# Regrouped K/V projections inside the attention loop, and three input buffers in the first layer norm

### Which function is being tuned?

```python
q = (x @ w_q.T).reshape(B, S, H, Hd)      # k, v alike; here x is layernorm(x)
scores = jnp.einsum('bqhd,bkhd->bhqk', q, k) * scale
p = jax.nn.softmax(scores, axis=-1)
o = jnp.einsum('bhqk,bkhd->bqhd', p, v).reshape(B, S, D) @ w_o.T
...
x = x + _layernorm(attn(_layernorm(x)))
x = x + _layernorm(ffn(_layernorm(x)))    # ffn: (silu(x @ wg.T) * (x @ wu.T)) @ wd.T
```

### What was edited?

In stage A the input has three buffers in place of two, the statistics of layer norms rotate over four sets of columns in place of two, and the transposes run two chunks behind the normalization in place of one. In the attention loop a round issues all four score steps first and then two groups of the next head's K (rounds 0 and 1) or V (rounds 2 and 3); before, a round had one K group between its second and third score step, and all four V groups came after the last PV round. The transposes of V now stand ahead of the column-sum matmul. The last layer norm waits chunk by chunk for the copies that it reads.

```diff
--- before.py
+++ after.py
@@ -124,7 +124,7 @@
     dWD = [C("dWDa"), C("dWDb")]
     dOC = C("dOC")
     dAC = [C("dAC0"), C("dAC1"), C("dAC2")]
-    dXA = [C("dXA0"), C("dXA1")]
+    dXA = [C("dXA0"), C("dXA1"), C("dXA2")]
     dXO = [C("dXO0"), C("dXO1")]
     dSP = [C("dSP0"), C("dSP1")]
     tTR = C("tTR")
@@ -184,7 +184,7 @@
     site_par = [0]
 
     def ln_site(src_v, src_s, dump, vwaits, swaits, psum_src=False):
-        par = site_par[0] % 2
+        par = site_par[0] % 4
         site_par[0] += 1
         SUM, M, M2, VE, SD, RS, SQ = range(7)
         for c, v in vwaits:
@@ -209,7 +209,7 @@
                                                  ALU.mult, ALU.subtract), (vI, 1))
         w("s", vI, vI.n)
         op("s", lambda e: e.activation(stat(par, SD), stat(par, VE), AF.Sqrt,
-                                       bias=Fv(ST + 16, [(1, 1)])), (sSd, 1))
+                                       bias=Fv(ST + 40, [(1, 1)])), (sSd, 1))
         w("v", sSd, sSd.n)
         op("v", lambda e: e.reciprocal(stat(par, RS), stat(par, SD)), (vI, 1))
         return par, M, RS
@@ -217,14 +217,14 @@
     op("g", lambda e: e.dma_start(Bv(IDENT, [(1, 128)]), idn[:, :]), (dM, 16))
     op("g", lambda e: e.dma_start(Bv(ONESC, [(1, 128)]), onc[:, :]), (dM, 16))
     op("g", lambda e: e.dma_start(Bv(ONESR, [(1, 128)], parts=1), onr[:, :]), (dM, 16))
-    op("g", lambda e: e.dma_start(Fv(ST + 16, [(1, 2)]), cst[:, :],
+    op("g", lambda e: e.dma_start(Fv(ST + 40, [(1, 2)]), cst[:, :],
                                   allow_slow_non_contiguous=True), (dM, 16))
     w("s", dM, 64)
 
     def a_stage1(tc):
-        slot = tc % 2
-        if tc >= 2:
-            w("y", vXA, tc - 1)
+        slot = tc % 3
+        if tc >= 3:
+            w("y", vXA, tc - 2)
         op("y", lambda e, slot=slot, tc=tc: e.dma_start(
             Fv(XS0 + slot * 2048, [(1, 2048)]),
             xb[tc * 128:(tc + 1) * 128, :]), (dXA[slot], 16))
@@ -232,8 +232,8 @@
         par, M, RS = ln_site(
             src_v=xs_v, src_s=xs_v,
             dump=lambda: Pv(2048, [(1, 2048)]),
-            vwaits=[(dXA[slot], 16 * (tc // 2 + 1))],
-            swaits=[(dXA[slot], 16 * (tc // 2 + 1))])
+            vwaits=[(dXA[slot], 16 * (tc // 3 + 1))],
+            swaits=[(dXA[slot], 16 * (tc // 3 + 1))])
         w("v", vI, vI.n)
         op("v", lambda e, par=par, M=M, RS=RS: e.tensor_scalar(
             stat(par, 7), stat(par, M),
@@ -242,7 +242,7 @@
         if tc >= 2:
             w("s", tTR, tc - 1)
         op("s", lambda e, slot=slot, par=par, RS=RS: e.activation(
-            Bv(OFM + slot * 2048, [(1, 2048)]),
+            Bv(OFM + (tc % 2) * 2048, [(1, 2048)]),
             Fv(XS0 + slot * 2048, [(1, 2048)]),
             AF.Identity, bias=stat(par, 7), scale=stat(par, RS)), (vXA, 1))
 
@@ -266,9 +266,11 @@
             Pv(0, [(128, 16), (1, 128)])), (vA, 1))
 
     a_stage1(0)
-    for tc in range(1, NTC):
+    a_stage1(1)
+    for tc in range(2, NTC):
         a_stage1(tc)
-        a_stage2(tc - 1)
+        a_stage2(tc - 2)
+    a_stage2(NTC - 2)
     a_stage2(NTC - 1)
 
     marks["A"] = {e: len(l) for e, l in ops.items()}
@@ -423,7 +425,7 @@
             op("s", lambda e, tc=tc, pair=pair: e.activation(
                 Bv(PTR + (tc % 4) * 1024, [(1, 1024)]),
                 Pv(pair * 1024, [(1, 1024)]),
-                AF.Exp, bias=Fv(ST + 17, [(1, 1)]), scale=QK), (sE, 1))
+                AF.Exp, bias=Fv(ST + 41, [(1, 1)]), scale=QK), (sE, 1))
 
         def emit_pv_round(r, h=h):
             w("t", sE, 16 * h + 4 * (r + 1))
@@ -477,19 +479,26 @@
             emit_scores_tc(4 * r + 1)
             if r >= 1:
                 emit_pv_round(r - 1)
-            if h + 1 < H:
-                emit_kv_group("K", h + 1, r)
-                emit_kv_evac("K", h + 1, r)
             emit_scores_tc(4 * r + 2)
             emit_scores_tc(4 * r + 3)
+            if h + 1 < H:
+                if r < 2:
+                    emit_kv_group("K", h + 1, 2 * r)
+                    emit_kv_evac("K", h + 1, 2 * r)
+                    emit_kv_group("K", h + 1, 2 * r + 1)
+                    emit_kv_evac("K", h + 1, 2 * r + 1)
+                else:
+                    emit_kv_group("V", h + 1, 2 * (r - 2))
+                    emit_kv_evac("V", h + 1, 2 * (r - 2))
+                    emit_kv_group("V", h + 1, 2 * (r - 2) + 1)
+                    emit_kv_evac("V", h + 1, 2 * (r - 2) + 1)
             emit_tree_round(r)
         emit_pv_round(3)
-        if h + 1 < H:
-            for g in range(4):
-                emit_kv_group("V", h + 1, g)
-                emit_kv_evac("V", h + 1, g)
         if h + 2 < H:
             emit_wkv(h + 2)
+        if h + 1 < H:
+            emit_vt(h + 1)
+            emit_vt_copies(h + 1)
         w("t", vsm, 4 * h + 4)
         if h + 1 < H:
             w("t", kv_evac[("V", h + 1, 3)])
@@ -500,9 +509,6 @@
                 Bv(ONESC, [(1, 128)]),
                 Bv(RB + half * 512, [(1, 512)]),
                 start=True, stop=True), ride)
-        if h + 1 < H:
-            emit_vt(h + 1)
-            emit_vt_copies(h + 1)
         w("v", tRB, h + 1)
         if h >= 1:
             w("v", vO, h)
@@ -716,8 +722,12 @@
 
     for qc in range(NQC):
         fr_v = (lambda qc=qc: Bv(OFM + qc * 2048, [(1, 2048)]))
-        vw = [(sFe, 16), (vFe, 16)] if qc == 0 else []
-        sw = [(vFe, 16), (sFe, 16), (tF, 64)] if qc == 0 else []
+        if qc < 4:
+            vw = [(sFe, 12 + qc + 1), (vFe, 12)]
+            sw = [(sFe, 12 + qc + 1), (vFe, 12), (tF, 64)]
+        else:
+            vw = [(vFe, 12 + qc - 4 + 1), (sFe, 16)]
+            sw = [(vFe, 12 + qc - 4 + 1), (sFe, 16), (tF, 64)]
         par, M, RS = ln_site(
             src_v=fr_v, src_s=fr_v,
             dump=lambda: Bv(WDA, [(1, 2048)]),
```

### Where does the old version spend its time?

One profiled execution on the slowest core, in us unless ns is written; L12 is line 12 of the kernel. 1 busy time (PEld: TensorE's weight loads), 2 busy tenths in 40 slices (PEclk: granted clock), 3 DMA queues, 4 the chain that ended last, 5 costly groups with the idle time before them and its releaser, 6 DMA issues.

```text
span 2871.9 us, 26751 instructions; the slowest of 8 cores (2862.3 to 2871.9 us)
## 1 busy us (share of the span) xinstructions
PE 2387.1 (83%) x10912; PEld 1062.1 (37%) x10912; DVE 648.1 (23%) x672; ACT 565.4 (20%) x621; POOL 157.7 (5%) x269
## 2 busy tenths in 40 slices
PE   2599777677777777778699999999999999999960
PEld 1344333233333323233344444444444444444420
DVE  6501332333333233345700010000100000000022
ACT  5412333333333333322110000000000000000011
POOL 0000000000000000000000000000000001111100
PEclk9999999989999988888799999999999999999985
DMA  5442010100011110343344444444444444545488
GB/s 169 132 75 43 15 23 15 23 15 15 15 18 20 17 21 8 57 90 117 81 74 80 75 76 79 74 79 75 75 79 74 75 71 68 80 69 79 68 128 148
DMA packets 67622, 186.33 MB, mean 65 GB/s; under 512 B 4912, under 2 KB 37680, under 8 KB 62256
## 3 DMA queue, kind: packets, MB, share of 16 engines
q0 software_dynamic: 64048, 159.47, 33.4%
q1 hardware_dynamic: 3456, 25.17, 2.8%
HBM read 302.12 MB, written 25.17 MB: 114 GB/s over the span
## 4 chain that ended last, share of the span: by engine, by line
PE 73%; DVE 10%; ACT 5%; DMA 5%; issue 4%; another core or an unknown queue 2%; ACTq 0%; DVEq 0%; POOL 0%; POOLq 0%; SPq 0%
PE ps L344 17%; PE ps L637 15%; PE ps L649 15%; PE ps L696 15%; PE ps L436 4%; PE ps L299 4%; DVE afp L509 4%; ACT abf L423 3%; DMA x2s<-afp 2%; DVE afp L192 2%; PE ps L414 1%; DMA out<-afp 1%; ACT abf L361 1%; DVE abf L386 1%
## 5 line engine op out<-in xcount | busy, mean ns | idle before, releaser
L344 PE MATMUL ps<-abf 128*128 128x512 bf16 x2048 | 491.3, 400 | 83.5 <-DVE afp L509 82.2
L696 PE MATMUL ps<-abf 128*128 128x512 bf16 x2048 | 449.9, 383 | 14.8 <-DVE abf L708 8.2
L637 PE MATMUL ps<-abf 128*128 128x512 bf16 x2048 | 454.8, 380 | 3.2 <-DVE abf L617 3.2
L649 PE MATMUL ps<-abf 128*128 128x512 bf16 x2048 | 452.5, 379 | 0.0
L344 PEld LDWEIGHTS ps<-abf 128*128 128x128 bf16 x2048 | 208.9, 103 | 360.0 <-issue 145.9
L423 ACT ACTIVATE abf<-ps,afp 128x1024 bf16<-128x1024 f32 x256 | 272.6, 1111 | 204.7 <-DVE abf L465 92.8
L696 PEld LDWEIGHTS ps<-abf 128*128 128x128 bf16 x2048 | 201.2, 99 | 263.5 <-issue 28.4
L637 PEld LDWEIGHTS ps<-abf 128*128 128x128 bf16 x2048 | 200.7, 98 | 246.8 <-issue 6.4
L649 PEld LDWEIGHTS ps<-abf 128*128 128x128 bf16 x2048 | 200.6, 98 | 241.4
L665 DVE TENSOR_TENSOR abf<-afp,ps 128x1024 bf16<-128x1024 f32 x64 | 78.2, 1221 | 809.9 <-PE ps L649 809.9
L414 PE MATMUL ps<-abf 128*128 128x512 bf16 x512 | 144.6, 383 | 98.7 <-ACT abf L423 73.1
(11 more groups left out here) (63 smaller groups left out, 949.1 us busy)
## 6 DMA issues: line engine op xcount, KB each, us to landing
abf<-wg POOLq DMA_DIRECT2D x64, 512.0 KB, 5.1
abf<-wu POOLq DMA_DIRECT2D x64, 512.0 KB, 5.1
abf<-wd POOLq DMA_DIRECT2D x64, 512.0 KB, 5.4
afp<-xb SPq DMA_DIRECT2D x24, 1024.0 KB, 6.0
abf<-wq POOLq DMA_DIRECT2D x16, 512.0 KB, 5.1
abf<-wk POOLq DMA_DIRECT2D x16, 512.0 KB, 5.1
abf<-wv POOLq DMA_DIRECT2D x16, 512.0 KB, 5.0
abf<-wo POOLq DMA_DIRECT2D x4, 2048.0 KB, 34.3
```

The lines of the kernel that those rows point to most:

```text
L344: op("t", lambda e, slot=slot, kc=kc, g=g, bank=bank: e.matmul(Pv(bank * 512, [(1, 512)]), Bv(W3 + slot * 2048 + kc * 128, [(1, 128)]), Bv ...
L637: op("t", lambda e, slot=slot_g, kc=kc, half=half, gb=gb: e.matmul(Pv(gb * 512 + half * 512, [(1, 512)]), Bv(W3 + slot * 2048 + kc * 128, ...
L649: op("t", lambda e, slot=slot_u, kc=kc, half=half, ub=ub: e.matmul(Pv(ub * 512 + half * 512, [(1, 512)]), Bv(W3 + slot * 2048 + kc * 128, ...
L696: op("t", lambda e, hc=hc, qc=qc, i=i, base=base, j=j: e.matmul(Pv(qc * 512, [(1, 512)]), Bv(GMAP[hc] + qc * 128, [(1, 128)]), Bv(base + i ...
```

### How long did it take before?

| what | value |
|---|---|
| time, median of 3 runs | 2875.68 us (2872.89 to 3079.71) |
| time of the profiled execution | 2873.51 us |
| its span, slowest of 8 cores | 2871.9 us |
| PE / DVE / ACT busy | 83% / 23% / 20% |
| granted clock of the cores | 0.940 to 0.946 |
| chain that ended last, by engine | PE 73%, DVE 10%, ACT 5%, DMA 5%, issue 4% |

### What happened to the run time?

Change in run time: -1.0%.

| | before | changed |
|---|---|---|
| median of all runs, us | 2880.64 (10 runs) | 2848.56 (10 runs) |
| profiled execution, us | 2873.51 | 2850.46 |
| its span, us | 2871.9 | 2848.9 |
| PE busy, us | 2387.1 | 2401.6 |
| chain: PE / ACT | 73% / 5% | 75% / 3% |

The ratio to the kernel before is 0.990 with a 95% interval of 0.9888 to 0.9911: 1.0% faster, about 28 us, where 1.6% was forecast. In some executions of every kernel here the cores of one die or of both show a lower granted clock and take longer; ratios and the times of the experiments leave those executions out, the medians in the table do not.

A forecast was written before the change was run, and what follows sets the result against it. The chain through TensorE's waits in the attention heads was taken to set the end; 4.3 us gained less 1.2 lost, net 3.1 us a head, 47 us over 15 heads: 2875.7 - 47 = 2829 us, range 2802 to 2850 us.

The forecast's parts named there:

- The direction: Whole kernel: faster by over 2% (below 2818 us) chance 0.32, within 2% 0.66, slower 0.02.
- The waits: Attention, per head: 2.04 and 0.84 us waits go, reciprocal's 5.87 us loses about 0.9, waits behind PV grow 1.44 to 1.85.
- The clock in the K and V groups: Attention: first K group after the reciprocal stays slow at 5.17 us, against 3.62 us for a later one.
- The sum: Attention, per head: 4.3 us gained less 1.2 us lost, net 3.1 us; 47 us over 15 heads.
- The first stage: Stage A: copies one more chunk late cost some microseconds at its end, earlier loads return some; zero in all.
- The risk named for a slower kernel: Attention: exponentials queue on ScalarE behind paired K and V copies, 1.5 us a round, 90 us, 2919 us; slower 0.02.
- The last layer norm: End of the kernel: held by its stores, so changing this layer norm gains zero.

### Why was the prediction wrong in size?

The gain was forecast at 47 us and came out at about 28 us (ratio 0.990, interval 0.9888 to 0.9911). The direction and the waits were right. What failed is the step that left TensorE's clock in the K and V groups as it was.

**Main cause.** The change removed 3.3 us of TensorE's waits in a head of the attention loop, and gave back 1.15 us of that as matmuls at half clock. The loop fell from 1007.1 to 977.5 us, by 29.6 us, and one more chunk of lag in the first stage cost 4.4 us.

**The waits: right.** Forecast: 2.04 us before the last PV round and 0.84 us before the column sum go, about 3.8 us of the 5.87 us for the reciprocal stay, and behind PV 1.85 us stand in place of 1.44. Measured: zero, zero, 3.82 and 1.82 us. Summed over a head, waits fell from 14.7 us (5.87 + 3 x 1.44 + 2.04 + 0.84 + 1.64 for V's copies) to 11.4 us (3.82 + 0.88 + 3 x 1.82 + 1.21).

**The clock in the K and V groups: the step that failed.** The sum took these groups at their old durations, slow only behind the reciprocal, and priced the longer waits behind PV by their length alone: nothing for the clock. But those waits, 1.41 + 0.41 us, now stand directly in front of a pair of groups, and 24 of 45 such pairs took 8.3 to 8.8 us in place of 7.07; the granted clock in the first 4 us of two of them was 0.57 and 0.66. In the kernel before, the groups of rounds 1 to 3 all took 3.62 us, at a granted clock of 1.00. These slow pairs cost 2.7 us a head. Against that, 0.3 us went behind the reciprocal, and 1.2 us at the last PV round and the V groups behind it, which had been slow behind the 2.04 us wait in 11 of 15 heads. The prediction did not see that second cost: its one head is among the quickest, with 5.17 us for the first K group, where the mean is 5.76 (so a slow first group costs 2.1 us and not 1.55), and heads 60.8 us apart, where the mean is 62.6. In all the clock cost 4.5 us a head in place of 3.3, 1.15 us more, or 17 us over 15 heads, about what the loop lacks of the 47 us. The distance of two reciprocals says the same: it fell from 62.6 to 60.4 us, by 3.35 us of waits less 1.15 us of clock, which is 2.2 us where 3.1 were forecast. The 14 distances give 31 us; the first head, which has no reciprocal before it and three slow pairs, got 3.3 us longer, and the stretch behind the last distance 1.7 us shorter.

That the slow pairs depend on the order of the work was shown on the chip. With both groups of rounds 1 to 3 moved in front of the waiting score steps, nearly the same waits (10.95 us a head in place of 11.4), and a first wait of 1.03 in place of 1.41 us, no pair of those rounds was slow and the kernel took 2810 to 2820 us, ratio 0.978 against 0.990. With one of the two groups put between PV and the third score step, the waits went too, and the kernel took 2719.93 us; the clock did not pay back for the denser work. With the reciprocal over half the columns, the first pair ran at full clock but 17 of 45 later pairs were still slow, so these do not need the wait for the reciprocal.

What in the order lets the clock fall stays open. The same 1.41 + 0.41 us come before slow pairs and before pairs of 7.07 us, and with the pairs moved the last PV round ran at full clock behind 2.04 us in all 15 heads, where it had been slow in 11 of 15 in the kernel before.

**The first stage: mis-sized.** It was put at zero: some microseconds at its end against earlier loads. The end cost 4.4 us (one transpose, 2.1, and one copy, 2.3). With the lag of one chunk restored, the stage ended 3.8 us sooner; the earlier loads returned nothing, for with that lag it ended at 120.0 us with three buffers and at 119.5 us with two, in the mean of the cores.

**The risk named for a slower kernel did not come.** It was that exponentials queue behind the paired copies of K and V. The waits for them were 1.41 and 0.41 us in 43 of 45 rounds, near the 1.85 us forecast. The last layer norm changed nothing either (90.4 to 89.8 us), as forecast.

The Trainium skill, page "TensorE: Matmul & The Clock Gate", section "The HAM clock gate", says that an idle array falls to half rate and sustained activity releases it. The trace agrees on both levels: 0.50 of full clock (1.2 GHz) behind the 3.82 us wait, 1.00 (2.4 GHz) four microseconds later. The falls behind 1.41 + 0.41 us, measured in 24 of 45 pairs, show that short waits close together have to be priced too.

### What carries over to other kernels?

When work is reordered, ask of each remaining wait what stands behind it: waits of 1.41 and 0.41 us in front of a long dense group also slowed the start of that group in half of the cases, which cost 2.7 us a head here. Read more than one head: the price of the clock before the change differs from head to head. Fill a wait that comes with every round with one group rather than putting two groups together where nothing waits (2720 against 2848 us here). A deeper software pipeline cost one more transpose and copy at its end here (4.4 us), and returned nothing.

### What was not expected of the hardware?

- The clock fell after waits of 1.41 and 0.41 us with 0.59 us of matmuls between them, in 24 of 45 cases. It fell in none of the 30 pairs that had waits of 1.03 us (once 1.31) and 0.41 us and then a PV round before them.
- The same wait can cost clock or not: behind 2.04 us the last PV round took 1.89 to 3.55 us in the kernel before, and 1.89 us in every head when the pairs of rounds 1 to 3 stood behind PV.
- Slow pairs cost nearly the same each time they are whole: 8.75 or 8.76 us is the most frequent value, 1.7 us over 7.07.
- The reciprocal costs VectorE 6548 ns for 1024 columns and 3346 ns for 512, about 6.3 ns a column, against 692 ns for an addition of 1024 bfloat16 columns. With 512 columns left out, the wait for it fell by as much as the reciprocal, from 3.82 to 0.61 us.
